# Seven and six scatter-added tiles in turn, shorter starts of stages and a spline bias added by VectorE, in a graph network kernel on one Trainium2 core

## The diff under test

In the scatter stage GpSimd sends 7 tiles of an even group and 6 of an odd one, and PE takes the remaining one or two. The second tile's wide product, made by ScalarE, is needed in odd groups alone; its 7 bank matmuls are split into 4 and 3 over two groups. Two of the wide buffers are cleared by ScalarE.

The edge vectors are all loaded in the first stage, and so is x, whose own stage is gone; the basis stage keeps more buffers, moves the squares to ScalarE and takes the steps of a pipeline in another order. The layout of the second weight of the tensor product, and the clearing of its sums, move into the basis stage, on GpSimd. In each spline stage the bias is no longer a matmul of one row: VectorE adds it as it evicts the own product, and clears the sums in seven pieces between the evictions.

```diff
             sp.dma_start(rel_d.rearrange("(k t e) -> t k e", k=K, t=P), dstf[:, :, :]).then_inc(stored, 16)
-            sp.wait_ge(stored, 48)
+            for rows_ in SPREAD:
+                sp.dma_start(x[rows_, :, :], by_node(x_in)[rows_]).then_inc(stored, 16)
+            sp.wait_ge(stored, 80)
+            sp.wait_ge(fetched, 16 * K)
...
+            for k in range(K):
+                act.dma_start(vectors[:, k, :, :].rearrange("p e w -> p (e w)"),
+                              attr3.rearrange("(k t e) w -> k t (e w)", k=K, t=P)[k]).then_inc(fetched, 16)
...
-def stage_basis(nc, ctx, attr3, basis_d, uni_all, ident):
+def stage_basis(nc, ctx, vectors, basis_d, uni_all, ident, W2, w2_d, wy_d, agg):
...
             pool.memset(knot[:, 4:5], 1.0).then_inc(consts, 1)
+            pool.dma_start(w2s[:, :, :].rearrange("h i u -> h (i u)"), W2).then_inc(w_loaded, 16)
+            pool.memset(zero[:, :], 0.0).then_inc(w_zeroed, 1)
+            pool.wait_ge(w_zeroed, 1)
+            pool.dma_start(wy_d.rearrange("f b h o -> f (b h o)"), zero[:, :]).then_inc(w_laid, 16)
+            pool.dma_start(w2_d[:, 0:7].rearrange("h i u w -> h (i u w)"), W2).then_inc(w_laid, 16)
+            pool.memset(agg[0:C, :], 0.0).then_inc(cleared, 1)
+            pool.wait_ge(w_scaled, 3)
+            pool.dma_start(w2_d[:, 7:10].rearrange("h i u w -> h (i u w)"),
+                           wsc[:, 0:3, :].rearrange("h i u -> h (i u)")).then_inc(w_laid, 16)
+            pool.wait_ge(w_laid, 48)
+            blocks = 0
+            for half in range(2):
+                low, high = slice(16 * half, 16 * half + 8), slice(16 * half + 8, 16 * half + 16)
+                u = slice(8 * half, 8 * half + 8)
+                for rows, part, b in ((low, B_S, 0), (high, A_S, 0), (low, B_G, 1), (high, A_G, 1), (low, SC_E, 2),
+                                      (high, SC_C, 2), (low, SC_V, 3), (high, SC_V, 4), (high, SC_V, 5)):
+                    pool.dma_start(wy_d[rows, b], w2_d[:, part, u, :].rearrange("h u w -> u h w")).then_inc(w_laid, 16)
+                    blocks += 1
+            pool.wait_ge(w_laid, 48 + 16 * blocks)
...
-            def load(k):
-                sp.dma_start(rows[k % 2][:, :, :].rearrange("p e w -> p (e w)"), av[k]).then_inc(loaded[k % 2], 16)
...
             for k in range(K):
                 sp.wait_ge(made, k + 1)
-                sp.dma_start(bv[k], bases[k % 2][:, :, :].rearrange("p t w -> p (t w)")).then_inc(stored[k % 2], 16)
-                if k + 2 < K:
-                    sp.wait_ge(turned_ready, k + 1)
-                    load(k + 2)
-            sp.wait_ge(stored[0], 16 * -(-K // 2))
-            sp.wait_ge(stored[1], 16 * (K // 2))
+                sp.dma_start(bv[k], bases[k % 3][:, :, :].rearrange("p t w -> p (t w)")).then_inc(stored[k % 3], 16)
...
-                pe.wait_ge(loaded[k % 2], 16 * (k // 2 + 1))
                 if k >= 2:
-                    pe.wait_ge(scaled, 3 * k - 3)
+                    pe.wait_ge(kept, k - 1)
                 for w in range(3):
-                    ins = pe.transpose(turned[k % 2][:, w, :], rows[k % 2][:, :, w], ident[:, :])
+                    ins = pe.transpose(turned[k % 2][:, w, :], vectors[:, k, :, w], ident[:, :])
...
+            def square(k):
+                act.wait_ge(kept, k + 1)
+                if k >= 2:
+                    act.wait_ge(normed, k - 1)
+                act.activation(sq[k % 2][:, :, :], raw[k % 3][:, :, :], ACT.Square).then_inc(squared, 1)
+
+            def root(k):
                 act.wait_ge(normed, k + 1)
-                act.activation(norm[:, :], norm[:, :], ACT.Sqrt).then_inc(rooted, 1)
-                act.wait_ge(clipped, k + 1)
+                act.activation(norm[k % 2][:, :], norm[k % 2][:, :], ACT.Sqrt).then_inc(rooted, 1)
+
+            def hats(k):
+                act.wait_ge(capped, k + 1)
                 if k >= 2:
                     act.wait_ge(made, k - 1)
                 for n in range(4):
-
-                    if n or k:
-                        act.wait_ge(hatted, 4 * k + n)
-                    act.activation(hab[:, :, :], clip[k % 2][:, :, :], ACT.Abs, bias=knot[:, n:n + 1])\
-                       .then_inc(away, 1)
+                    if 4 * k + n >= 2:
+                        act.wait_ge(hatted, 4 * k + n - 1)
+                    act.activation(hab[n % 2][:, :, :], clip[k % 3][:, :, :], ACT.Abs, bias=knot[:, n:n + 1]).then_inc(away, 1)
                     act.wait_ge(away, 4 * k + n + 1)
-                    act.activation(hat[k % 2][:, :, :, n].rearrange("p t w -> p w t"), hab[:, :, :], ACT.Relu,
+                    act.activation(hat[k % 2][:, :, :, n].rearrange("p t w -> p w t"), hab[n % 2][:, :, :], ACT.Relu,
                                    bias=knot[:, 4:5], scale=-1.0).then_inc(hatted, 1)
+
+            act.wait_ge(consts, 5)
+            square(0)
+            square(1)
+            root(0)
+            for k in range(K):
+                hats(k)
+                if k + 2 < K:
+                    square(k + 2)
+                if k + 1 < K:
+                    root(k + 1)
+                if k == 0:
+                    act.wait_ge(w_loaded, 16)
+                    act.activation(wsc[:, 0, :], w2s[:, WC, :], ACT.Copy, scale=PW_V).then_inc(w_scaled, 1)
+                    act.activation(wsc[:, 1, :], w2s[:, WE, :], ACT.Copy, scale=PW_V * 1.5 ** 0.5).then_inc(w_scaled, 1)
...
+            def clipped_positions(k):
+                dve.wait_ge(turned_ready, k + 1)
+                if k >= 3:
+                    dve.wait_ge(united, k - 2)
+                    dve.wait_ge(squared, k - 2)
+                    dve.wait_ge(hatted, 4 * k - 8)
+                dve.tensor_copy(raw[k % 3][:, :, :], turned[k % 2][:, :, :]).then_inc(kept, 1)
+                dve.wait_ge(kept, k + 1)
+                dve.tensor_scalar(clip[k % 3][:, :, :], raw[k % 3][:, :, :], 3.0, 0.0, ALU.mult, ALU.max).then_inc(clipped, 1)
+                dve.wait_ge(clipped, k + 1)
+                dve.tensor_scalar(clip[k % 3][:, :, :], clip[k % 3][:, :, :], 3.0, None, ALU.min).then_inc(capped, 1)
+
+            def lengths(k):
+
+                dve.wait_ge(squared, k + 1)
+                if k >= 2:
+                    dve.wait_ge(united, k - 1)
+                dve.tensor_reduce(norm[k % 2][:, :], sq[k % 2][:, :, :].rearrange("p w t -> p t w"), AX_X, ALU.add)\
+                   .then_inc(normed, 1)
+
+            def unit(k):
+                dve.wait_ge(rooted, k + 1)
+                dve.reciprocal(norm[k % 2][:, :], norm[k % 2][:, :]).then_inc(inverted, 1)
+                dve.wait_ge(inverted, k + 1)
+                dve.tensor_tensor(uni_all[:, J + P * k:J + P * k + P, :].rearrange("p t w -> p w t"), raw[k % 3][:, :, :],
+                                  bc(norm[k % 2][:, :], [P, 3, P], 1), ALU.mult).then_inc(united, 1)
+
+            clipped_positions(0)
+            clipped_positions(1)
+            lengths(0)
...
             for k in range(K):
...
+                if k + 2 < K:
+                    clipped_positions(k + 2)
+                if k + 1 < K:
+                    lengths(k + 1)
+                unit(k)
+                products(k)
...
-            for q in range(Q):
-                sp.dma_start(brow[:, q, :], bias.rearrange("(a c) -> a c", a=1)).then_inc(own_loaded, 16)
-            sp.wait_ge(zeroed, 2)
+            sp.dma_start(brow[:, :], bias.rearrange("(a c) -> a c", a=1).broadcast_to([NP, C])).then_inc(bias_loaded, 16)
+            sp.wait_ge(zeroed, 1)
...
-            keep_turned(0)
-            for n, (b0, count) in enumerate(GROUPS):
-                if n + 1 < len(GROUPS):
-                    keep_turned(n + 1)
-                act.wait_ge(own_ready, n + 1)
-                act.activation(own[:, b0:b0 + count, :].rearrange("p b c -> p (b c)"), product[n % 2][0:NP, 0:C * count],
-                               ACT.Copy).then_inc(own_kept, 1)
+            for n in range(len(GROUPS)):
+                keep_turned(n)
...
-            chain.do(dve.memset(agg[:, :], 0.0))
+            dve.wait_ge(bias_loaded, 16)
+            piece = -(-AGG // len(GROUPS))
+            for n, (b0, count) in enumerate(GROUPS):
+                dve.wait_ge(own_ready, n + 1)
+                dve.tensor_tensor(own[:, b0:b0 + count, :],
+                                  product[n % 2][0:NP, 0:C * count].rearrange("p (b c) -> p b c", c=C),
+                                  bc(brow[:, :], [NP, count, C], 1), ALU.add).then_inc(own_kept, 1)
+                dve.memset(agg[:, piece * n:min(AGG, piece * n + piece)], 0.0).then_inc(blank, 1)
+            dve.wait_ge(blank, len(GROUPS))
...
-                    pe.matmul(product[n % 2][0:NP, P * i:P * i + P], hT[n % 2][:, NP * i:NP * i + NP],
-                              diag[:, :, :].rearrange("r q c -> r (q c)"), start=True, stop=False)
-                    ins = pe.matmul(product[n % 2][0:NP, P * i:P * i + P], ones[:, :],
```

(193 more changed lines are left out.)

139 lines of the change are left out of this document (46 added, 93 removed).

## The computation

```python
edge_index = jnp.stack([src, dst])
h = jnp.maximum(_layernorm(x, axis=-1), 0.0)
x = x + _L0_gnn_ref(h, src, dst, edge_attr_3, edge_attr_10, edge_weight, W1, W2)   # tensor product by edge
h = jnp.maximum(_layernorm(x, axis=-1), 0.0)
x = x + _L1_gnn_ref(h, src, dst, edge_weight, L1_weight)
h = jnp.maximum(_layernorm(x, axis=-1), 0.0)
x = x + _L2_gnn_ref(h, L2_W, L2_b, src, dst)                                       # mean of neighbours
h = jnp.maximum(_layernorm(x, axis=-1), 0.0)
x = x + _L3_gnn_ref(h, edge_index, edge_attr_3, ...)                               # three spline convolutions

# layer 1: rows = src, cols = dst
gathered = x[cols] * vals[:, None]
z = jax.ops.segment_sum(gathered, rows, num_segments=x.shape[0])
return z @ weight

# layer 3, one convolution: 8 of 64 kernel weights by the fractional edge position
z = jnp.einsum('nc,kco->nko', x, W)
for s in range(basis.shape[1]):
    msg = msg + basis[:, s, None] * z[src, wi[:, s]]
agg = jax.ops.segment_sum(msg, dst, num_segments=n)
cnt = jax.ops.segment_sum(ones, dst, num_segments=n)
return agg / jnp.clip(cnt, 1.0)[:, None] + x @ R + b
```

## Baseline

| what | value |
|---|---|
| time, median of 3 runs | 13698.49 us (13697.69 to 13705.43) |
| the profiled execution's own time | 13698.05 us |
| its span in the trace | 13695.9 us |
| busy share of the span | PE 78%, ACT 72%, POOL 70%, DVE 54% |

### Profiler output for the unedited kernel

How to read it: one execution, slowest core, us unless ns; L and a number is a source line. 1 busy time by engine, 2 the same in 40 slices (tenths; PEclk the granted TensorE clock), 3 DMA queues, 4 the chain that set the end, 5 groups by cost and what they waited for, 6 DMA issues and landing times. The chain is left out here.

```text
span 13695.9 us, 312547 instructions
## 1 busy us (share of the span) xinstructions
PE 10672.5 (78%) x79641; PEld 6218.9 (45%) x79641; DVE 7445.4 (54%) x21679; ACT 9914.0 (72%) x37173; POOL 9523.5 (70%) x9002
## 2 busy tenths in 40 slices
PE   1888888799999999799976666667666667666666
PEld 1444444445555555588863333334333334333333
DVE  4888888866666666555543333334333334333333
ACT  3444444466666666577759888886888886988887
POOL 1666666567777777577747777775777775777775
PEclk5999999999999999799979999998999998999998
DMA  3333333233333333100001111111111111111110
GB/s 115 69 69 68 68 69 69 60 46 44 44 44 44 44 44 41 32 12 12 12 16 21 21 21 21 21 20 23 21 21 21 21 21 21 21 21 21 21 21 21
DMA packets 989769, 487.13 MB, mean 36 GB/s; under 512 B 662198, under 2 KB 928902, under 8 KB 987908
## 3 DMA queue, kind: packets, MB, share of 16 engines
q0 software_dynamic: 426368, 147.29, 9.5%
q1 hardware_dynamic: 502370, 209.22, 6.3%
q10 hardware_dynamic: 60960, 129.78, 3.4%
HBM read 412.95 MB, written 72.58 MB: 35 GB/s over the span
## 5 line engine op out<-in xcount | busy, mean ns | idle before, releaser
L724 POOL DMA_INDIRECT got_s<-table,idx_s x4992 | 4767.7, 955 | 1603.2 <-issue 1483.9
L768 ACT ACTIVATE xk_s<-got_s,bas_s 128x32 f32<-128x32 f32 x19968 | 4421.0, 309 | 370.6 <-DMA got_s<-table,idx_s 357.5
L880 PE MATMUL cross_s<-spot_s,xk_s 128*128 128x256 f32 x9984 | 3450.4, 438 | 1532.4 <-ACT xk_s L768 1320.0
L880 PEld LDWEIGHTS cross_s<-spot_s,xk_s 128*128 128x128 f32 x9984 | 1623.8, 201 | 3284.8 <-issue 1761.5
L783 DVE TENSOR_TENSOR agg<-agg,out_s 128x16 f32 x5040 | 819.9, 163 | 3773.6 <-PE out_s L838 3767.6
L1581 POOL DMA_INDIRECT sums_d<-sc_acc,sc_row x1248 | 2075.0, 1663 | 701.4 <-issue 359.3
L1725 PE MATMUL sc_bank<-sc_wide,sc_owner 128*128 128x512 f32 (+1 forms) x5880 | 2296.1, 548 | 46.2 <-DVEq L1657 42.6
L1027 POOL DMA_INDIRECT p_got<-table,p_idx x1672 | 1600.3, 957 | 804.0 <-issue 478.6
L817 DVE TENSOR_TENSOR spot_s<-bas_s,place_s 128x256 f32<-128x256 f32 x4992 | 2079.1, 417 | 2.6
L1605 ACT ACTIVATE sc_wide<-sc_hot,sc_msg 128x100 f32<-128x100 f32 x6656 | 1827.2, 456 | 0.0
L1725 PEld LDWEIGHTS sc_bank<-sc_wide,sc_owner 128*128 128x128 f32 x5880 | 1086.2, 190 | 1265.9 <-issue 1251.3
(11 more groups left out here) (297 smaller groups left out, 10483.0 us busy)
## 6 DMA issues: line engine op xcount, KB each, us to landing
p_hid<-hid_d ACTq DMA_DIRECT2D x209, 512.0 KB
sc_line<-srcf_d SPq DMA_DIRECT2D x209, 384.0 KB
got_s<-table,idx_s POOLq DMA_INDIRECT x4992
bas_s<-basis_d SPq DMA_DIRECT2D x624, 80.0 KB
p_win<-table SPq DMA_DIRECT2D x1680, 2.0 KB
p_got<-table,p_idx POOLq DMA_INDIRECT x1672
sc_win<-table SPq DMA_DIRECT2D x1664, 2.0 KB
sums_d<-sc_acc,sc_row POOLq DMA_INDIRECT x1248
```

Source lines behind the costliest of these rows:

```text
L724: pool.indirect_dma_start(out=got[b][:, j, :], out_offset=None, in_=table[:, :], in_offset=bass.IndirectOffsetOnAxis(ap=idx[b][:, j:j + 1] ...
L768: ins = act.activation(xk[s][:, j, k, :], got[b][:, j, :], ACT.Copy, scale=bas[b][:, j, k:k + 1])
L880: ins = pe.matmul(cross[j // 2][:, :, j % 2, :], xk[s][:, j, :, :].rearrange("p k c -> p (k c)"), spot[s][:, j, :, :].rearrange("p k n -> ...
```

## A guess before measuring

PE was taken to set the scatter stage's pace before, GpSimd after. Savings there, in the basis and first stages, at the tensor product's start and in the splines sum to 245 us: 13450 us predicted, 13355 to 13545.

## On the chip

New time over old: 0.9769, so faster.

The kernel takes 13387.76 us after the change (median of 4 runs, 13375.3 to 13393.52), against 13701.96 us before on the same chip. The ratio is 0.9769, with a 95% interval of 0.9753 to 0.9786: 314 us less. The range of the prediction (13355 to 13545) holds it; the predicted 13450 us lies 62 us above it.

A forecast was written before the change was run, and what follows sets the result against it.

The forecast's parts named there:

- The scatter stage: Scatter stage: GpSimd sets the pace at 12.1 or 12.8 us a group; 100 us saved, shorter clearing included.
- a loss that did not come: Scatter stage: first scatter of a trip waits for one sent two before; up to 3.7 us a trip, 190 us.
- The stages ahead of the first layer norm: Basis stage about 7.5 us a step, 70 us less; loading x early 10 less, longer first stage about 5 more.
- The start of the tensor product: Tensor product waits for its weight until 288.8; zeroing and indexing let it start about 20 us earlier.
- The splines: Spline stages: 25 bias matmuls of 0.72 us fall out of each start; 17 us each, 50 in all.
- The slower side: Scatter stage: PE, no longer full, falls to half clock; about 20 us a group, 15100 us; slower given 0.02.

## Looking back

### Why the prediction was right in direction and range, and which terms were off

**The main cause of the result.** The scatter stage gave 160 of the 322 us by which the profiled span fell. Before, PE set its pace, with 13.1 us a group, of which 10.9 were bank matmuls; GpSimd waited 1.6 us a group for sums. The change takes a quarter of the bank matmuls away and gives GpSimd half a scatter a group more. GpSimd then sends without a pause, 1.55 us and 0.30 of issue each, and sets the pace with 12.5 us a group (2600.4 us over 208). Two runs show that: with 104 scatters and their tiles' sums left out and the bank matmuls unchanged the kernel took 13168 us, 204 us less by the ratios (25 us were expected if the round through PE, VectorE and ScalarE set the pace); with PE's bank matmuls for the second tile left out and the scatters unchanged it took 13372 us, no less by the ratios (0.9768 and 0.9769), where 560 us less were expected if PE set the pace.

**The scatter stage: the mechanism was right, and a term was mis-sized.** The prediction said that GpSimd would set the pace at 12.1 us a group (by its own terms, 13 times 1.85 by 2, it is 12.0), or 12.8 if the first scatter of a group kept an extra 0.7 us. The measured 12.5 lies between, as the extra is still there in part: the mean scatter takes 1616 ns, not 1552, 86 us in all. But the extra does not belong to the first of a group: of the 154 scatters over 1.8 us only 9 are first ones, and 152 run beside one VectorE product, the equality matrix times a mask. Before, 204 of 205 long ones were both, so that place and product could not be told apart. That the product stretches them is not shown, as no run moved it. Then the prediction subtracted a loss that did not come. Each scatter waits until the one before it into the same table has landed, that is, until its data are in DRAM. 26 scatters a trip of four groups go round four tables, so a trip's first two wait for ones sent only two before; up to 3.7 us a trip, 190 us in all, were allowed for, and 100 us net were forecast. In the trace a landing never kept a scatter beyond the usual 0.3 us. The bound was too loose: that no scatter had waited with four turns between them said only that a landing took less than 7.4 us. With all scatters sent into one table each followed the last after 4.0 us on average, 3.7 to 3.9 in most, about two turns of 1.85 us, so the wait fits almost wholly into the two turns. Shorter clearing ahead of the loop and a shorter end behind it gave the remaining 21 us of the 160 (12 and 9).

**The stages ahead of the first layer norm: 79 us less, 75 forecast, from errors that partly cancel.** The basis stage was limited by VectorE waiting for a transpose behind a load; that is gone. A step was forecast at about 7.5 us by ScalarE and takes 6.16: with a second buffer between the two functions that ScalarE applies in turn, such a pair starts every 1.38 us, not 1.64, four times a step. Over 13 steps the 1.3 us a step are 17 us better than forecast. Against it, GpSimd clears the tensor product's sums in this stage with a memset of 10.76 us, and a clip of VectorE that otherwise takes 0.36 us lasts 10.75 us beside it. With that memset put back to its old stage the clip took 0.36 us and the layer norm started 10.4 us earlier; the next stage then gave half of that back, and one run of 13381 us can't tell whether the rest reaches the end. The first stage, which now loads the edge vectors and x as well, ends 7.1 us later (40.25, not 33.15), where 5 were forecast.

On that clip, the Trainium skill, "GPSIMD Engine Reference", section "Key points", says that GpSimd shares its SBUF interfaces with VectorE and names contention with VectorE instructions in a 2-port perf mode or with two SBUF inputs. This case's trace agrees that the two contend: the clip, which has one fp32 input from SBUF, took 10.75 us beside the memset and 0.36 without it. In which mode it ran no row shows.

**The start of the tensor product: 23 us less, 20 forecast.** PE had waited for the laid-out weight until 288.8 us. Now PE's first product waits for another small load, and the first gather for ScalarE's indices, which come behind 16 transfers that ScalarE issues to zero the tables.

**The splines: 60 us less, 50 forecast.** The 25 one-row bias matmuls of 0.72 us in each start were rightly named, as the run with the bias back on PE shows: 86 us slower than after by the ratios, and 49.3 us from the first gather to ScalarE's first product instead of 26.1. The forecast counted only their own 18 us a stage. It missed that PE's products of each node's own features, which stand between them, are slowed as well: 0.72 us each between bias matmuls, 0.43 alone, both at half clock. So 25 of them cost 24 us of PE, and the start differs by 23. Without them VectorE's evictions and clearing pieces, 2.4 us a group, set the pace of the start, and moving that work to VectorE costs some 3 us of the gain (49.3 against 46.4 before). The clock rises too, to 0.80 for the last 17 us of the start, but it explains little: at half clock PE needed 2.59 us a group, hardly more than VectorE's 2.4.

**The slower side** that was named, a half clock in the scatter stage, did not come to pass. The granted clock there fell from 1.00 to 0.92, and PE had room for it, since it is no longer what the stage waits for: with a part of its matmuls left out the clock fell to 0.78 and the stage was no longer.

### What to carry to other kernels

When two engines share a job tile by tile, read the pace of each from its own rows and move work until the next engine is full; then prove it by taking work from each in turn, for only the one that sets the pace shortens the time. A wait that was never seen gives only an upper bound for what it waits for, and a loss taken from such a bound should be entered as a range, not as its middle. In a short start of a stage, look for small matmuls of one row that only add a bias: they cost their own time, and here that of the matmuls between them as well.

### What was not expected of the hardware

- With all scatter-adds of 128 rows sent into one table in DRAM, the next one started mostly 3.7 to 3.9 us after the one that it waited for; the send itself takes 1.55 us.
- Of 154 scatter-adds that took more than 1.8 us, 152 ran beside the same VectorE product. The cause stays open.
- A memset of GpSimd of 10.76 us held a VectorE operation of 0.36 us to 10.75 us, until 0.2 us behind its own end (54.52 and 54.73 us).
- PE was granted half its clock, 0.50, through 50 us in which one-row matmuls alternated with full ones, busy for 41 of them, and 0.80 in 17 us without one-row matmuls, busy for 7.5. At the same half clock a full one took 0.72 us between one-row ones and 0.43 alone.
